# Second one-head attention stage: products from pairs of f16 pieces in place of f32 products

## The edit

The turned block, the projected block and the two weight matrices of the stage are each kept as two f16 pieces: the value rounded to f16, and the rest. A product is then three f16 matmuls summed in f32 (first by first, first by rest, rest by first). ScalarE writes the first pieces as part of the copies it made before; VectorE makes the rests `x_rest` and `g_rest`; GpSimd splits the weights once, ahead of the stage. The turned block gets two buffers. The projection of the next block stands before the fourth turn in TensorE's queue instead of behind it, and its copy on ScalarE moves likewise.

```diff
+        wqk2 = sb("wqk2", [P, 2, D], F16)
+        wv2 = sb("wv2", [P, 2, D], F16)
+        x2 = sb("x2", [P, 2, 2, S], F16)
+        g2 = sb("g2", [P, 2, S], F16)
...
+            def pairs_product(to, left, rows, right, cols):
+                nc.tensor.matmul(to, left[:, 0, rows], right[:, 0, cols], start=True, stop=False)
+                nc.tensor.matmul(to, left[:, 0, rows], right[:, 1, cols], start=False, stop=False)
+                return nc.tensor.matmul(to, left[:, 1, rows], right[:, 0, cols], start=False, stop=True)
...
# TensorE, projection
                 if not gated:
+                    pe.wait_ge(s["weights"], 1)
+                    pe.wait_ge(s["xlo"], it + 1)
+                    pairs_product(bank[1][:, :], wqk2, slice(0, D), x2[:, it % 2, :, :], slice(0, S)).then_inc(s["q_ps"], 1)
                     return
...
# TensorE, value rows
+                        ins = pairs_product(to, x2[:, it % 2, :, :], rows, wv2, slice(0, D))
...
# TensorE, scores
-                    if gated:
-                        pe.wait_ge(s["k"], it + 1)
+                    pe.wait_ge(s["k" if gated else "glo"], it + 1)
...
+                    ins = pairs_product(to, g2, rows, x2[:, it % 2, :, :], slice(0, S))
...
# TensorE, order in a block
                 mix(it, 1, first)
+                if not last and not gated:
+                    queries_keys(it + 1, False)
                 turn(it, 3, False)
-                if not last:
+                if not last and gated:
                     queries_keys(it + 1, False)
...
# ScalarE
-                nc.scalar.copy(xnT[:, :], bank[0][:, :]).then_inc(s["xT"], 1)
+                nc.scalar.copy(xnT[:, :] if gated else x2[:, it % 2, 0, :], bank[0][:, :]).then_inc(s["xT"], 1)
...
+                    nc.scalar.activation(g2[:, 0, :], bank[1][:, :], ACT.Identity, bias=bq, scale=float(D) ** -0.5
+                                         ).then_inc(s["q"], 1)
...
                 turned(it, 2, first)
+                if not last and not gated:
+                    q_copy(it + 1)
                 turned(it, 3, first)
...
# VectorE
+            def x_rest(it):
+                v.wait_ge(s["xT"], it + 1)
+                nc.vector.tensor_tensor(x2[:, it % 2, 1, :], bank[0][:, :], x2[:, it % 2, 0, :], ALU.subtract
+                                        ).then_inc(s["xlo"], 1)
+
+            def g_rest(it):
+                v.wait_ge(s["q"], it + 1)
+                nc.vector.scalar_tensor_tensor(out=g2[:, 1, :], in0=bank[1][:, :], scalar=float(D) ** -0.5, in1=g2[:, 0, :],
+                                               op0=ALU.mult, op1=ALU.subtract).then_inc(s["glo"], 1)
...
                 final(it, 0)
+                if not gated and it + 1 < B:
+                    x_rest(it + 1)
                 final(it, 1)
+                if not gated and it + 1 < B:
+                    g_rest(it + 1)
...
             statistics(0, True)
+            if not gated:
+                x_rest(0)
+                g_rest(0)
             statistics(1)
...
# GpSimd, ahead of the stage
+            nc.gpsimd.tensor_copy(wqk2[:, 0, :], wqk[:, :])
+            lines["gpsimd"](nc.gpsimd.tensor_copy(wv2[:, 0, :], W("v1")))
+            nc.gpsimd.tensor_tensor(wqk2[:, 1, :], wqk[:, :], wqk2[:, 0, :], ALU.subtract)
+            nc.gpsimd.tensor_tensor(wv2[:, 1, :], W("v1"), wv2[:, 0, :], ALU.subtract).then_inc(C1["weights"], 1)
```

More of the change, by code:

```diff
@@ L319, in queries_keys @@
                     pe.wait_ge(s["x_out"], it * T - T + 1)
-                nc.tensor.matmul(bank[1][:, :], W("q0") if gated else wqk[:, :], xnT[:, :], start=True, stop=True
-                                 ).then_inc(s["q_ps"], 1)
                 if not gated:
+                    pe.wait_ge(s["weights"], 1)
+                    pe.wait_ge(s["xlo"], it + 1)
+                    pairs_product(bank[1][:, :], wqk2, slice(0, D), x2[:, it % 2, :, :], slice(0, S)).then_inc(s["q_ps"], 1)
                     return
+                nc.tensor.matmul(bank[1][:, :], W("q0"), xnT[:, :], start=True, stop=True).then_inc(s["q_ps"], 1)
                 if not start:
@@ L347, in values @@
                     pe.wait_ge(A["wvo"], 1)
-                rows_of(xnT, wvo[:, :] if gated else W("v" + layer))
-            def rows_of(turned, w):
                 for t in range(T):
-                    ins = nc.tensor.matmul(bank[3][:, t * D:(t + 1) * D], turned[:, t * P:(t + 1) * P], w,
-                                           start=True, stop=True)
+                    to, rows = bank[3][:, t * D:(t + 1) * D], slice(t * P, (t + 1) * P)
+                    if gated:
+                        ins = nc.tensor.matmul(to, xnT[:, rows], wvo[:, :], start=True, stop=True)
+                    else:
+                        ins = pairs_product(to, x2[:, it % 2, :, :], rows, wv2, slice(0, D))
                 ins.then_inc(s["v_ps"], 1)
@@ L360, in scores @@
                     pe.wait_ge(s["q"], it + 1)
-                    if gated:
-                        pe.wait_ge(s["k"], it + 1)
+                    pe.wait_ge(s["k" if gated else "glo"], it + 1)
                 if not early:
                     pe.wait_ge(s["p"], it * T + t - 1)
-                nc.tensor.matmul(bank[4 + t % 2][:, :], qT[:, t * P:(t + 1) * P], kT[:, :] if gated else xnT[:, :],
-                                 start=True, stop=True).then_inc(s["s_ps"], 1)
+                to, rows = bank[4 + t % 2][:, :], slice(t * P, (t + 1) * P)
+                if gated:
+                    ins = nc.tensor.matmul(to, qT[:, rows], kT[:, :], start=True, stop=True)
+                else:
+                    ins = pairs_product(to, g2, rows, x2[:, it % 2, :, :], slice(0, S))
+                ins.then_inc(s["s_ps"], 1)
             def turn(it, t, early):
@@ L453, in x_copy @@
                     act.wait_ge(s["v_ps"], it)
-                nc.scalar.copy(xnT[:, :], bank[0][:, :]).then_inc(s["xT"], 1)
+                nc.scalar.copy(xnT[:, :] if gated else x2[:, it % 2, 0, :], bank[0][:, :]).then_inc(s["xT"], 1)
             def q_copy(it):
                 act.wait_ge(s["q_ps"], it + 1)
-                nc.scalar.activation(qT[:, :], bank[1][:, :], ACT.Identity, bias=bq,
-                                     scale=1.0 if gated else float(D) ** -0.5).then_inc(s["q"], 1)
+                if gated:
+                    nc.scalar.activation(qT[:, :], bank[1][:, :], ACT.Identity, bias=bq).then_inc(s["q"], 1)
+                else:
+                    nc.scalar.activation(g2[:, 0, :], bank[1][:, :], ACT.Identity, bias=bq, scale=float(D) ** -0.5
+                                         ).then_inc(s["q"], 1)
             def head_copy(name):
```

## What the kernel has to compute

```python
def _L1_attn_ref(x, W_qkv):              # x: (8, 512, 128), normalised
    qkv = jnp.einsum('bnd,ed->bne', x, W_qkv)
    q, k, v = ...                        # three parts of 128
    attn = jnp.einsum('bnd,bmd->bnm', q * DIM ** (-0.5), k)
    attn = jax.nn.softmax(attn, axis=-1)
    return jnp.einsum('bnm,bmd->bnd', attn, v)

x = x + _L0_attn_ref(_layernorm(x), ...)
x = x + _L0_ffn_ref(_layernorm(x), ...)  # 16 experts
x = x + _L1_attn_ref(_layernorm(x), L1_attn_W_qkv)
x = x + _L1_ffn_ref(_layernorm(x), ...)  # 16-head attention, then 4 experts
```

## Where the time went without the edit

| | before |
|---|---|
| median of 3 runs | 847.69 us |
| the profiled execution, its own time | 848.89 us |
| its span in the profile | 847.1 us |
| busy: TensorE, VectorE, ScalarE, GpSimd | 83%, 69%, 58%, 47% |
| 252 to 348 us (the stage from its first scores): TensorE matmuls by line | mixes L388 34.3, scores L365 33.8, turns L375 19.6, value rows L352 9.0, projections L320 7.8 us |
| the same stretch, VectorE | row maxima L571 21.9 us |
| 300 to 312 us, busy of 12.00 us | TensorE 12.00, VectorE 7.93, ScalarE 7.20, GpSimd 9.22 |
| granted TensorE clock, 240 to 252 us, 252 to 264, then to 348 | 0.50, 0.80, 1.00 |

### One profiled run, no edit

The page is one execution under the profiler, slowest core; times in us unless marked ns, Lnnn a source line. Parts: engine busy times, 40 slices in busy tenths (PEclk is TensorE's granted clock), DMA queues, the critical chain, the costliest instruction groups (busy, mean ns, idle before and its releaser), DMA issues.

```text
span 847.1 us, 15729 instructions
## 1 busy us (share of the span) xinstructions
PE 700.4 (83%) x5688; PEld 421.2 (50%) x5688; DVE 580.6 (69%) x1330; ACT 490.2 (58%) x1070; POOL 393.9 (47%) x423
## 2 busy tenths in 40 slices
PE   2999987299829999689999989998999888099980
PEld 1567666189817777433434333333333233078880
DVE  2467777333326764789898989998999992437772
ACT  0454453033206556269888878888898886046650
POOL 5265676800077756240434338351834242217774
PEclk9999999599959999869999999999999998579995
DMA  4899000147511002022213013110403111257850
GB/s 163 339 418 375 13 13 26 46 130 234 147 38 25 17 6 51 1 51 32 58 16 61 14 38 89 38 39 14 113 14 58 33 44 33 91 155 235 238 162 21
DMA packets 82013, 78.11 MB, mean 92 GB/s; under 512 B 54789, under 2 KB 72190, under 8 KB 79376
## 3 DMA queue, kind: packets, MB, share of 16 engines
q1 hardware_dynamic: 76992, 66.22, 26.9%
q0 software_dynamic: 4800, 9.82, 3.6%
q10 hardware_dynamic: 144, 1.06, 0.4%
HBM read 33.95 MB, written 31.68 MB: 77 GB/s over the span
## 4 chain that ended last, share of the span: by engine, by line
PE 46%; DVE 25%; issue 11%; ACT 7%; POOL 6%; DMA 3%; POOLq 0%; SPq 0%; ACTq 0%; DVEq 0%
DVE qrows L1070 16%; PE psum L936 7%; PE psum L365 6%; PE psum L388 6%; ACT shared L1023 5%; PE psum L922 4%; PE psum L756 3%; PE psum L768 3%; POOL out L1496 3%; PE psum L375 3%; PE psum L320 2%; PE psum L352 1%; PE psum L959 1%; PE psum L911 1%; PE psum L964 1%
## 5 line engine op out<-in xcount | busy, mean ns | idle before, releaser
L1070 DVE TENSOR_REDUCE qrows<-psum 128x2 f16<-128x1024 f32 x256 | 297.0, 1221 | 22.6 <-PE psum L911 21.3
L1023 ACT ACTIVATE shared<-psum 128x512 f32<-128x512 f32 x512 | 268.7, 602 | 52.9 <-PE psum L922 49.3
L936 PE MATMUL psum<-shared,vh 128*32 128x256 f32 x2048 | 162.2, 396 | 0.0
L922 PE MATMUL psum<-qs,ks 32*128 32x512 f16 x512 | 141.9, 390 | 3.5 <-ACT shared L1023 3.4
L911 PE MATMUL psum<-ks,qs 32*128 32x512 f16 x512 | 101.7, 398 | 11.9 <-DVE qrows L1070 11.3
L922 PEld LDWEIGHTS psum<-qs,ks 32*128 32x128 f16 x512 | 40.7, 91 | 113.0 <-ACT shared L1023 75.4
L472 ACT ACTIVATE pr<-psum,nmax 128x512 f32<-128x512 f32 x64 | 44.0, 687 | 78.4 <-DVE nmax L571 77.2
L388 PEld LDWEIGHTS psum<-vv,pr 128*128 128x128 f32 x512 | 64.4, 192 | 16.3 <-issue 14.4
L1241 POOL TENSOR_TENSOR qT<-qT,r_all 128x512 f32<-128x512 f32 x7 | 8.9, 1274 | 131.0 <-ACT qT L1029 131.0
L388 PE MATMUL psum<-vv,pr 128*128 128x128 f32 x512 | 69.0, 278 | 0.0
L936 PEld LDWEIGHTS psum<-shared,vh 128*32 128x32 f32 x2048 | 42.8, 109 | 52.3 <-issue 36.5
(11 more groups left out here) (224 smaller groups left out, 1262.9 us busy)
## 6 DMA issues: line engine op xcount, KB each, us to landing
shared<-experts SPq DMA_DIRECT2D x35, 578.0 KB, 4.6
slots<-rg SPq DMA_DIRECT2D x17, 1040.0 KB, 27.3
rg<-slots SPq DMA_DIRECT2D x19, 260.0 KB, 3.2
x_rows<-x SPq DMA_DIRECT2D x8, 256.0 KB, 2.9
slots<-rg SPq DMA_DIRECT2D x2, 1024.0 KB, 6.4
rg<-slots SPq DMA_DIRECT2D x16, 128.0 KB, 2.5
expert_rows<-yo SPq DMA_DIRECT2D x16, 128.0 KB, 4.2
w_all<-weights ACTq DMA_DIRECT2D x1, 1034.0 KB, 5.5
```

Source lines behind the costliest of these rows:

```text
L922: nc.tensor.matmul(x, ks[rows, n // G % 2, n % G, c, :], qs2[rows, n % 2, :], start=True, stop=True).then_inc(s["t_full"], 1)
L936: ins = nc.tensor.matmul(MIX[32 * j:32 * j + 32, part], vh[:, n // G % 2, at:at + 32], ptm[:, m % 4, j, part], start=(n % 2 == 0 and c == ...
L1023: ins = nc.scalar.activation(ptm[:, m % 4, k % 4, :], x, ACT.Exp, scale=SCALE_H)
L1070: return nc.vector.tensor_reduce(qrows[:, n // G % 2, n % G, t, 32 * j + 24:32 * j + 57:32], pair, AX, ALU.max, negate=True)
```

## Measured

Slower: a run takes 0.92% more time than it did.

| | before | after |
|---|---|---|
| median of 5 runs each | 847.69 us | 855.49 us |
| lowest and highest | 846.72 to 849.48 us | 853.59 to 856.41 us |
| ratio, 95% interval | | 1.0092 (1.0076 to 1.0109) |
| the profiled execution, its own time | 848.89 us | 856.41 us |
| its span in the profile | 847.1 us | 854.6 us |

The change costs 7.8 us. The page of the kernel after, its span, the engines, busy tenths of two of them and the clock in 40 slices, and the row that answers to the earlier trace rows (busy, mean ns of one, idle before). That f16 matmul of unchanged code costs what it did.

The account below looks back on a forecast made before the run. It took the VectorE-lengthened chain between blocks, no longer TensorE, as the limit: seven hand-overs +3.5 us, stage's beginning +1.2, last block -0.9, together +3.8 on 847.7, giving 851.5 us, range 846.0 to 855.5.

Parts of the forecast that it names:

- two VectorE passes in a chain that had no slack: Fourth row maximum to next block's first: x and g rests, 0.69 us each plus 0.05 to start, lengthen 5.01 to 6.05 us.
- TensorE's saving: Per block, scores save about 1.0 us, projection 0.25, value rows perhaps 0.25: about 1.5 us less of some 12.
- The other half of the block: First to fourth row maximum, about 7 us: VectorE fills some 6.4, so faster scores give back only 0.5 us.
- The seven together: Seven hand-overs between the stage's blocks, each +0.5 us, give +3.5 us.
- The stage's ends: Beginning +1.2 us, both rests ahead of the second block's statistics on VectorE; last block, without rests, -0.9 us.
- the price of TensorE's waiting: TensorE, no longer the limit, waits in front of projection and score; no separate cost was given for this.
- The form of the products: Value rows on TensorE: weight loads grow from 8 to 12, yet perhaps 0.25 us saved; follow-up rival blamed this form.
- The projection's earlier place in the queue: TensorE's queue: said not to help, as the x copy still ends after the fourth exponential; no size given.
- The strongest case that was put for the other side: Rests hide behind turns and mixes, TensorE stays limit, eight blocks save 1.3 us each: 837.5 us; chance of faster 0.16.

## Afterwards

### Why the prediction was right in its direction and short in its size

The forecast was slower, 851.5 us, or 3.8 us more than before; measured were 855.49 us and 7.8 us more, at the edge of the range of 846.0 to 855.5, twice the loss that was forecast. In the traces, 5.0 us of the loss lie in the stage itself (from the first gathering of its rows to the last copy of its statistics, 115.6 us before and 120.6 after) and 2.6 behind it.

**The main cause, two VectorE passes in a chain that had no slack, was forecast rightly.** Between the fourth row maximum of a block and the first of the next, exponential, copy, projection, copy and first score already followed one another without a gap, 5.0 us. The change puts the x rest and the g rest, 0.69 us each, into it. The forecast was 6.05 us, and 5.96 were measured. With the rests made only for the first block, and every f16 product kept, the stage took 111.6 us, against 120.6 in the kernel after and 115.6 before, and the whole 839.05 us against 848.51 of the kernel before in the same set. The f32 kernel with the two passes put in took 127.1 us for the stage and 861.37 for the whole, against 846.84 before. There the same stretch grew from 5.00 to 6.53 us. So the passes cost, 1.53 us a hand-over, and the f16 products give part of it back.

**TensorE's saving was put too high, and it did not matter.** The forecast was 1.5 us less work a block, with 0.64 us for three f16 products of 512 columns (three times the 0.20 of its own row would be 0.60; in the kernel after they take about 0.65). TensorE was busy 12.00 of 12.00 us before in the stretch from 276 to 288 us, and 10.22 after; per block that is 11.36 against 10.3, 1.1 us less. From the products alone it is an estimated 1.3 us: in the chain of waits an f32 score between other work takes 0.86 us (0.89 is the mean of a pair), against 0.65, and the projection is taken to save as much; the value rows fell from 0.89 to 0.66. The ends of matmuls are modelled, so the busy time is not exact to 0.2 us. Since it waits, what it saved shows as idle time (1.57 us ahead of the projection).

**The other half of the block gave 0.23 us back, not 0.5.** From the first to the fourth maximum it is 6.36 us before and 6.13 after. The forecast took a block of 12.0 us as the ordinary one. That was a stretch in which TensorE also turns rows for the next stage, and the block in it took 11.77. An ordinary one is 11.36 us, and in its first to fourth maximum VectorE was busy for 5.86 of 6.36 us, so there was little to give, and a hand-over lost 0.73 us and not 0.5. In the last hand-overs, where TensorE does that extra work, it lost only 0.31 or 0.32. The seven together, the clock left aside, lost 3.5 us: the forecast's number, by luck, from two errors that cancel.

**The stage's ends came out close.** The beginning cost 0.9 us (forecast 1.2), and the last block gave back 0.7 (forecast 0.9). These terms make 3.7 us, and the forecast of 3.8 had no others.

**The step that failed is the price of TensorE's waiting, which the sum put at nothing.** The prediction said "TensorE, no longer the limit, waits in front of projection and score", and counted the wait at the full clock, as if TensorE afterwards went on as before. It had no term for a lower clock, in the stage or behind it; 1.4 and 2.6 us of the 7.8 lie there. The 1.4 us are in the fourth block. There a VectorE copy of the statistics is late by 0.8 us, before the change too. After the change TensorE stood 2.41 us, its granted clock fell to 0.50 (1.2 GHz), and the block took 14.30 us. With a filler matmul of 1.12 us in that wait, the clock stayed at 1.00 and the block took 12.91 us. The Trainium skill, page "TensorE: Matmul & The Clock Gate", part 1, tells the same of the clock: the throttled state is the default, and activity releases it. By that rule, the trace agrees: 1.2 GHz behind the idle time, and 2.4 behind work.

**2.6 us lie behind the stage, in code that was not changed, and the forecast had nothing for them.** That part takes 497.7 us before and 500.3 after. It begins with the 16-head attention, where the rows of VectorE's reduction into `qrows` (min, median and longest ns, first and last start) mark the time. Kernel before, then kernel after:

```profile
L1070 DVE TENSOR_REDUCE qrows<-psum x256: 1196/1220/1234, 349.4 to 696.6; 128x2 f16<-128x1024 f32 x128
```

```profile
L1109 DVE TENSOR_REDUCE qrows<-psum x256: 1197/1220/1233, 354.4 to 703.9; 128x2 f16<-128x1024 f32 x128
```

So 2.3 of the 2.6 us lie between the first and the last of these (347.2 us before, 349.5 after), and the rest of the program takes 150.5 and 150.7. Windows of the kernel before (from, to, length; busy us and instructions of PE, PEld, DVE, ACT, POOL; granted clock; DMA share; GB/s):

```profile
352.00:480.00 128.00, 118.47 (x1164) 47.03 (x1162) 117.12 (x125) 100.77 (x202) 47.00 (x45) 0.92 0.20 38
480.00:600.00 120.00, 111.17 (x1168) 44.08 (x1168) 110.00 (x142) 101.04 (x216) 54.03 (x53) 0.99 0.21 48
```

and of the kernel after:

```profile
352.00:480.00 128.00, 115.68 (x1113) 46.20 (x1111) 115.57 (x134) 95.26 (x191) 43.73 (x41) 0.91 0.16 37
480.00:600.00 120.00, 111.32 (x1159) 43.40 (x1158) 109.65 (x138) 101.11 (x216) 52.63 (x52) 0.97 0.18 40
```

The mean granted clock is 0.92 and 0.99 before, 0.91 and 0.97 after. The eight traces divide in the same way by their clock from 480 to 600 us. In four it is 0.97: the kernel after, its repetition, the one with the projection behind the fourth turn again, and the f32 one with the two passes. They need 349.5 to 349.8 us for the stretch of the reduction. In the other four it is 0.99: the kernel before, and the ones with the filler, with the waits moved ahead of the third product, and with the rests made once. They need 346.9 to 347.8. So the lost time goes with time at the lower clock, and no run changed the clock alone there. The changed kernel has two traces, which agree, and every other kernel one; the executions of a single kernel spread more widely than these differences (852.36 to 856.24 us with the filler). Why the clock falls there in one trace and not in another stays open. That it depends on when the stage ends is a guess, and no run moved that alone.

Two rivals fell. The form of the products, with 12 weight loads for the value rows in place of 8, is not the cost: with all of it and the rests made once the stage is 4.0 us shorter than before. (The kernel as a whole is faster by 9.5 us, or 1.0%. Between the traces, 3.8 us of that lie behind the stage, where from 700 to 760 us its granted clock was 0.80 against 0.69 before, and 2.0 ahead of it, which no edit explains.) The projection's earlier place in the queue is not either: with the old order back the block was 12.09 us, the same.

The strongest case that was put for the other side, that the rests would hide behind turns and mixes and give 837.5 us, did not happen, because turns and mixes are TensorE's work and the rests delay what TensorE must do next. Where the rests were taken out, the 839.05 us are close to its number by luck: it had counted some ten microseconds in the stage, and 4.0 lie there. And it is half true for a small edit: with each wait moved ahead of the one product in three that reads the rest, all the work kept, the block fell from 12.09 to 11.29 us and the time to 845.75 us, 0.3% below the kernel before (interval 0.9955 to 0.9989).

### What to carry to other kernels

Before work is moved off a full engine, follow the second chain from one block to the next and count its slack: here it had none, and 1.1 us less of TensorE's busy time was paid with two passes of together 1.5 us on the path between two blocks; the block went from 11.36 to 12.09 us. A sum of partial products can begin with those whose operands are ready; place the wait ahead of the product that needs it, not ahead of the group. When TensorE becomes the engine that waits, look for the block in which it waits longest, since a fall of the clock there, 1.4 us here, is charged on top; and take the ordinary block's length from several blocks, not from one.

### What the runs showed of the hardware

- A VectorE pass over 128x512 f32 elements in PSUM with a f16 operand from SBUF and a f16 result took 0.69 us, the same as the reduction over f32 (0.69) and as the subtraction with an f32 operand. The f16 operand saved nothing. The Trainium skill, page "VectorE: DVE Perf Modes", section "The perf-mode tier table", puts `tensor_tensor` with any operand in PSUM at the single rate; the trace agrees, with 0.69 us.
- The granted clock fell in the fourth block when the idle time around the projection was 2.41 us in one piece (14.30 us for the block) or 1.10 and 0.64 (13.85), and stayed when it was 0.74 and 0.52 (12.91), or 0.38 and 0.64 with f32 products (13.42). It stayed, too, in the ordinary blocks of the changed kernel, where TensorE stood 1.57 us ahead of each projection.
- A VectorE copy of 128x8 elements took 1.02 us in place of 0.17 while a GpSimd operation over 128x512 f32 elements (1.05 us) ran. It ended 0.02 or 0.03 us behind that operation in each of the eight traces, and took 0.64 to 1.02 us according to how far the operation had come when it started. The Trainium skill, page "GPSIMD Engine Reference", section "Specifications", says that GpSimd's ways into SBUF are shared with VectorE, with contention for VectorE instructions that run in a two-port mode or read two inputs from SBUF; the traces agree that the two do not overlap, with those ends, and no row shows the mode of the copy. While a GpSimd instruction that issues an indirect DMA was under way, the same copy took 0.17 us in two traces.
- A f16 matmul of 128 columns with its own weight load repeated every 0.055 us at full clock, so twelve took 0.66 us where the four f32 products that they replace (eight records) took 0.89.
